# Rank products of the last attention step: another PSUM bank, and a later place in TensorE's queue

## The chip, the cores and the metric

The kernel runs on one core of a Trainium2 chip. The metric is device time in microseconds (us) of one execution. Time before the change: 861.25 us, the median of 3 runs (861.08 to 861.83). One more execution was taken with the hardware profiler; all rows below come from it.

## The reference, cut to what matters

The input x has 16 batches of 512 tokens of 256 numbers. Each token is layer-normalised (xn), and three things are added up: the token itself, a linear attention over its batch, and a mixture of experts.

```python
Q, K = elu(xn @ Wq.T + bq) + 1, elu(xn @ Wk.T + bk) + 1
V = xn @ Wv.T + bv
KV = einsum('bnd,bne->bde', K, V)
Z = einsum('bnd,bd->bn', Q, K.sum(axis=1) + 1e-6)
attn = (einsum('bnd,bde->bne', Q, KV) / Z[..., None]) @ Wo.T + bo
scores = sigmoid(xn @ gate_weight.T)          # 16 experts, best 4 out of the best 2 groups of 4
moe = sum over the 4 chosen experts e: weight[e] * (silu(xn @ expert_up[e]) @ expert_down[e])
shared = silu(xn @ shared_up) @ shared_down   # hidden size 512
out = x + attn + moe + shared
```

## The kernel before

Every product runs on TensorE as three fp32r products of high and low halves (`split3`, L316). The kernel has two stages.

**Attention steps.** A loop over the B = 16 batches `c` (TensorE's part L1356 to L1425). In each step TensorE makes keys and gate scores (banks A[0] to A[3]), queries (A[0], A[1]), the product of tokens and keys `m` (A[2]), its product with the folded output weight `p` (A[2], A[3], L1409), and the attention rows `c` (all four A banks, c_done). Between these it places the four quarters of the shared expert: `up(n)` into X[n % 2] (six products of 512 columns) and `down(n)` into Y (twelve products of 256 columns), where n = 4c to 4c + 3. ScalarE takes each `up` through silu (L619) and rounds it to its high half (L624); VectorE makes the low half (`hidden_low`, L996), and only then may `down` go. VectorE also does the routing: group scores, best experts and the mask of chosen experts (`mask_r`, L910). `rank_batch` (L1342 to L1348, six small products) then counts, for each token, how many tokens chose the same expert before it, and `route_slots` (L927 to L955) turns the ranks into rows of a DRAM table `rows_by_expert`. `route_chain` (L959 to L991) finishes the slots. GpSimd scatters each batch's tokens into that table with indirect transfers, 16 for a batch (`scatter_row` L491, `scatter_first` L497). Each of them stands in GpSimd's queue behind a wait on some event of TensorE.

In the steps 0 to 14 the ranks stand at the end of the step, in bank X[1]. In the last step (c = 15, `after` is False) the order is written out apart: the slots are wanted soon, since the plan of the expert stage hangs on them. There TensorE does `m`, the ranks into X[0], `down(n)`, a wait until VectorE has read the ranks (rank_read, set by L955), `up(n + 2)` into the same X[0], `down(n + 1)`, `p`, `up(n + 3)`, `c`, and the last two `down`. VectorE does in this order (L1166 ff.): `hidden_low(n)`, the routing up to the mask, `hidden_low(n + 1)`, the low half of `m` (L1181), `route_weights`, `route_slots`, the low half of the queries (L1006), `set_shape` of expert weights (L824), `hidden_low(n + 2)`, the low halves of `p` (L1018), `route_chain`, `count_units`, `hidden_low(n + 3)`, the attention rows (L1025, L1028), `set_low`, `plan_units`, `shared_sum` (L1012), `plan_rows` (ends at L1134). ScalarE does silu and rounding of n + 2 (L619, L624), `set_high` (L611, which waits for `set_shape`), the high halves of `p` (L688), and silu and rounding of n + 3.

**Expert stage.** The plan is a table of 143 units of 256 rows of one expert. SyncE waits for it (plan_ready), reads row numbers from it (L323) and loads each unit's rows (L425) and running sums (L435), seven and four units ahead; a load of rows can wait for the last batch's scatters (L424). TensorE turns the rows (L1445) and does the expert's up and down products, ScalarE silu, VectorE the weighting (L1256), and GpSimd scatters each unit's result with two indirect transfers (L574). Eight stores bring the final rows to the output.

Of the kernel before, what the change touches and what calls it, by code (L numbers as in the profile page):

```python
# [21 lines left out]
def attention_and_routed_ffn(  # L22
# [17 lines left out]
    B, S, D = x.shape  # L40
    E, _, I = expert_up.shape
    T = B * S
    KD = D // P
# [36 lines left out]
    with ExitStack() as ctx:  # L80
# [647 lines left out]
        def _(dve):  # L728
# [196 lines left out]
                return (c + 1) * S > CAP  # L925

            def route_slots(c):  # L927
                bank = X[0] if c == B - 1 else X[1]
                ranks = bank[:, 0:SUB * E].rearrange("p (s e) -> p s e", e=E)
                counts = bank[:, SUB * E:(SUB + 1) * E]  # L930
                V.tensor_copy(chain[0][:, :, LEFT], token_at[:, SUB * c:SUB * (c + 1)])
                dve.wait_ge(rank_done, c + 1)
                if may_overflow(c):
                    step(V.scalar_tensor_tensor(out=over_key[:, :], in0=counts, scalar=float(CAP), in1=over_key[:, :],
                                                op0=ALU.is_gt, op1=ALU.add))
                V.tensor_copy(so_far_at[:, c + 1], counts)
                slots = V.scalar_tensor_tensor(out=masked[:, :, :], in0=ranks, scalar=2.0,
                                               in1=region[:, 1].unsqueeze(1).to_broadcast([P, SUB, E]),
                                               op0=ALU.mult, op1=ALU.add)
                if not may_overflow(c):  # L940
                    slots.then_inc(rank_read, 1)
                    return
                settled()
                step(V.scalar_tensor_tensor(out=over_id[:, :], in0=over_key[:, :], scalar=float(E), in1=order[:, :],
                                            op0=ALU.mult, op1=ALU.add))
                settled()
                step(V.tensor_tensor(over_beats[:, :, :], over_id[:, :].unsqueeze(1).to_broadcast([P, E, E]),
                                     over_id[:, :].unsqueeze(2).to_broadcast([P, E, E]), ALU.is_gt))
                settled()
                step(V.tensor_reduce(over_id[:, :], over_beats[:, :, :], AX_X, ALU.add))  # L950
                settled()
                step(V.scalar_tensor_tensor(out=over_by[:, :], in0=over_id[:, :], scalar=float(2 * OVER_ROWS),
                                            in1=over_off[:, :], op0=ALU.mult, op1=ALU.add))
                settled()
                V.scalar_tensor_tensor(out=beyond[:, :, :], in0=ranks, scalar=float(CAP),  # L955
                                       in1=over_by[:, :].unsqueeze(1).to_broadcast([P, SUB, E]), op0=ALU.is_ge,
                                       op1=ALU.mult).then_inc(rank_read, 1)
# [315 lines left out]
        def _(pe):  # L1273
# [42 lines left out]
            def up(n, par):  # L1316
                if n < SH:
                    pe.wait_ge(set_lo, n + 1)
                wait(pe, silu_done, n - 1)
                e = n % SH  # L1320
                split3(X[n % 2][:, :],
                       [(ws[:, e, 0, h * I:(h + 1) * I], ws[:, e, 1, h * I:(h + 1) * I], xt_h[:, par, h, :],
                         xt_l[:, par, h, :]) for h in range(KD)]).then_inc(up_done, 1)
# [15 lines left out]
            def rank_batch(c, bank):  # L1339
                pe.wait_ge(mask_ready, c + 1)  # L1340
                wait(pe, counted_up, c)
                T_.matmul(bank[:, 0:SUB * E], earlier[:, :], mask_r[:, :, :].rearrange("p s e -> p (s e)"),  # L1342
                          start=True, stop=False, skip_group_check=True)
                T_.matmul(bank[:, 0:(SUB + 1) * E].rearrange("p (s e) -> p s e", e=E), ones_wide[:, :],
                          so_far[:, :].unsqueeze(1).to_broadcast([P, SUB + 1, E]), start=False, stop=False,
                          skip_group_check=True)
                for s in range(SUB):
                    last = T_.matmul(bank[:, (s + 1) * E:(SUB + 1) * E].rearrange("p (s e) -> p s e", e=E),  # L1348
                                     ones_wide[:, :],
                                     mask_r[:, s, :].unsqueeze(1).to_broadcast([P, SUB - s, E]),  # L1350
                                     start=False, stop=s == SUB - 1, skip_group_check=True)
                last.then_inc(rank_done, 1)

            for c in range(B):
                n = SH * c
                par = c % 2  # L1356
                after = c + 1 < B
                if c == 0:
                    pe.wait_ge(turned_lo, 3)
                pe.wait_ge(xt_lo, KD * (c + 1))  # L1360
                for s in range(SUB):
                    if s < 2:
                        wait(pe, attn_ready, SUB * (c - 1) + s + 3)
                    cols = slice(s * P, (s + 1) * P)
                    split3(A[s][:, 0:KG],
                           [(xt_h[:, c % 2, h, cols], xt_l[:, c % 2, h, cols], wkg_h[:, h, :], wkg_l[:, h, :])
                            for h in range(KD)]).then_inc(k_done, 1)
                if c == 0:
                    fold_output()
                else:  # L1370
                    down(n - 2)
                for h in range(KD):
                    pe.wait_ge(k_ready, SUB * c + h + 1)
                    cols = slice(h * P, (h + 1) * P)
                    split3(A[h][:, :],
                           [(wqT_h[:, d, cols], wqT_l[:, d, cols], xt_h[:, c % 2, d, :], xt_l[:, c % 2, d, :])
                            for d in range(KD)]).then_inc(q_done, 1)
                if c == 0:
                    up(n, par)
                else:  # L1380
                    down(n - 1)
                    pe.wait_ge(rank_read, c)
                up(n + 1, par)
                pe.wait_ge(k_lo, c + 1)
                pe.wait_ge(xr_lo, c + 1)
                for h in range(KD):
                    cols = slice(h * P, (h + 1) * P)
                    last = split3(A[2][:, h * D:(h + 1) * D],
                                  [(xr_h[:, s, cols], xr_l[:, s, cols], k_h[:, s, :], k_l[:, s, :])
                                   for s in range(SUB)])  # L1390
                last.then_inc(m_done, 1)
                if not after:
                    pe.wait_ge(silu_done, n + 1)
                    rank_batch(c, X[0])
                down(n)
                if not after:
                    pe.wait_ge(rank_read, c + 1)
                up(n + 2, par)
                down(n + 1)
                if after:  # L1400
                    turn_batch(c + 1)
                pe.wait_ge(m_lo, c + 1)
                if c == 0:
                    pe.wait_ge(folded_lo, 1)
                    pe.wait_ge(eps_ready, 1)
                    pe.wait_ge(consts_cast, 1)
                for h in range(KD):
                    cols = slice(h * P, (h + 1) * P)
                    T_.matmul(A[2 + h][:, 0:PW], ones_wide[:, :], eps_rows[:, :], start=True, stop=False)  # L1409
                    split3(A[2 + h][:, 0:PW],  # L1410
                           [(m_h[:, d, cols], m_l[:, d, cols], wvo_h[:, d, :], wvo_l[:, d, :])
                            for d in range(KD)], start=False).then_inc(p_done, 1)
                up(n + 3, par)
                pe.wait_ge(p_lo, KD * (c + 1))
                pe.wait_ge(q_lo, c + 1)
                for s in range(SUB):
                    if s >= 2 and after:
                        pe.wait_ge(xt_lo, KD * (c + 1) + s - 1)
                    cols = slice(s * P, (s + 1) * P)
                    split3(A[(s + 2) % SUB][:, 0:PW],  # L1420
                           [(q_h[:, d, cols], q_l[:, d, cols], p_h[:, d, :], p_l[:, d, :])
                            for d in range(KD)]).then_inc(c_done, 1)
                if after:
                    pe.wait_ge(silu_done, n + SH)
                    rank_batch(c, X[1])  # L1425
                if after:
                    up(n + SH, (c + 1) % 2)
# [78 lines left out]
```

## Time and profile before

| | us |
|---|---|
| median of 3 runs | 861.25 (861.08 to 861.83) |
| the profiled execution, its time | 863.48 |
| the profiled execution, its span from the first to the last instruction | 861.5 |
| GpSimd busy in the span | 575.7 (67%) |
| VectorE busy | 697.8 (81%) |
| TensorE busy | 743.8 (86%) |

The profile gives for each instruction its start and length on its engine, and for idle time what ended it. PE is a product on TensorE, PEld its weight load, DVE VectorE, ACT ScalarE, POOL GpSimd, SPq the queue of SyncE that issues transfers. Matmuls overlap: the start-to-start distance is what they cost. PEclk is TensorE's granted clock as a share of full speed (2.4 GHz). The last attention step lies between 411 and 446 us, the plan ends at about 459 us, the expert stage fills the rest.

### The profile page before, as it was taken

Reading aid. Unit: us, or ns where it says so; the run is one execution under the profiler, and the core shown is the slowest. Engines: PE = TensorE matmul, PEld = TensorE weight load, DVE = VectorE, ACT = ScalarE, POOL = GpSimd, SP = SyncE. Lnnn points to the kernel's source line nnn. Section 1 sums busy time; section 2 is a strip of 40 time slices with the busy share of each in tenths; the row PEclk is TensorE's granted clock in tenths of the full one; section 3 lists DMA queues with packets and bytes.
Section 4 is the critical chain, followed back from the end, with each engine's and each line's share of the span. In section 5 each row is a group of like instructions: output and inputs, shape, how many; then the busy total and the mean of one; then the engine's idle time right before and its main releaser. Section 6 shows DMA issues by size and latency. Waiting matters only on the chain.

```text
span 861.5 us, 19903 instructions
## 1 busy us (share of the span) xinstructions
PE 743.8 (86%) x5264; PEld 678.1 (79%) x5264; DVE 697.8 (81%) x2390; ACT 565.6 (66%) x1142; POOL 575.7 (67%) x581
## 2 busy tenths in 40 slices
PE   4999999999999999999864987878888887888940
PEld 4899999999999999999863877777777776777830
DVE  5989999999999999999974887778777877787850
ACT  4876677776678676677512776767766776776730
POOL 1046667766677766776655677777777777777770
PEclk9999999999999999999985999999999999999985
DMA  6145544555545534433326999999999999999999
GB/s 175 68 145 209 197 147 173 198 185 206 183 151 183 192 135 150 153 116 127 114 99 237 285 327 336 328 321 329 342 311 333 337 333 317 336 331 332 328 313 304
DMA packets 142317, 202.16 MB, mean 235 GB/s; under 512 B 16176, under 2 KB 117184, under 8 KB 142208
## 3 DMA queue, kind: packets, MB, share of 16 engines
q1 hardware_dynamic: 114144, 116.47, 43.5%
q0 software_dynamic: 28064, 84.43, 25.5%
q8 instruction: 45, 0.74, 0.4%
q14 instruction: 64, 0.52, 0.2%
HBM read 104.19 MB, written 105.04 MB: 243 GB/s over the span
## 4 chain that ended last, share of the span: by engine, by line
PE 52%; DMA 22%; DVE 9%; issue 6%; POOL 3%; SPq 2%; ACT 1%; DVEq 1%; POOLq 0%; ACTq 0%
PE bank_a L316 24%; PE bank_y L316 11%; PE bank_x L316 11%; DMA rows_by_expert<-xn,f_id 10%; DMA x_in<-rows_by_expert 6%; DMA xn<-rows_by_expert 5%; POOL rows_by_expert L574 3%; DVE xn L1256 2%; PE bank_a L1445 2%; PE bank_a L1289 2%; DVE hs_l L1267 1%; SPq L435 1%; PE bank_x L1348 1%; SPq L323 1%; ACT xt_h L698 1%
## 5 line engine op out<-in xcount | busy, mean ns | idle before, releaser
L574 POOL DMA_INDIRECT rows_by_expert<-xn,f_id x286 | 278.0, 972 | 96.1 <-issue 55.2
L491 POOL DMA_INDIRECT rows_by_expert<-xn,slots_now x192 | 193.2, 1006 | 112.8 <-issue 45.2
L698 ACT CAST xt_h<-bank_a 128x512 fp32r<-128x512 f32 x143 | 83.9, 586 | 70.7 <-PE bank_a L1445 64.2
L1244 DVE TENSOR_TENSOR xt_l<-bank_a,xt_h 128x512 fp32r<-128x512 f32 x143 | 98.1, 686 | 25.6 <-ACT xt_h L698 24.7
L316 PE MATMUL bank_y<-ws,hs_h 128*128 128x256 f32 x512 | 95.7, 284 | 1.4 <-DVE hs_l L996 1.4
L497 POOL DMA_INDIRECT rows_by_expert<-xn,slots_now x64 | 79.8, 1247 | 22.8 <-issue 13.6
L316 PE MATMUL bank_x<-xt_h,ws 128*128 128x512 f32 x256 | 93.3, 406 | 1.0 <-DVE beyond L955 1.0
L316 PEld LDWEIGHTS bank_y<-ws,hs_h 128*128 128x128 f32 x512 | 82.2, 191 | 4.5 <-DVE hs_l L996 1.6
L718 ACT ACTIVATE hid<-bank_x 128x256 f32<-128x256 f32 x143 | 54.8, 383 | 40.4 <-PE bank_x L316 37.4
L316 PE MATMUL bank_y<-ws,hs_l 128*128 128x256 f32 x256 | 73.1, 285 | 0.0
L1445 PE MATMUL bank_a<-ident,xn 128*128 128x128 f32 x288 | 47.8, 291 | 23.4 <-DMA xn<-rows_by_expert 22.6
L316 PE MATMUL bank_a<-we,hs_h 128*128 x288 | 63.0, 311 | 5.3 <-DVE hs_l L1267 1.9
L651 ACT ACTIVATE k_f<-bank_a,minus_one 128x256 f32<-128x256 f32 x64 | 30.4, 474 | 55.7 <-PE bank_a L316 53.9
L316 PE MATMUL bank_y<-we,hs_h 128*128 x284 | 61.2, 308 | 6.4 <-issue 3.9
L316 PE MATMUL bank_x<-xt_h,k_h 128*128 128x256 f32 x288 | 64.9, 287 | 1.9 <-DVE xt_l L1244 1.9
L1445 PE MATMUL bank_a<-ident,x_in 128*128 128x128 f32 x284 | 44.8, 280 | 23.5 <-DMA x_in<-rows_by_expert 23.3
L1256 DVE SCALAR_TENSOR_TENSOR xn<-bank_a,w,xn 128x256 f32<-128x256 f32 x144 | 62.5, 475 | 0.4 <-PE bank_a L316 0.3
L316 PE MATMUL bank_x<-xt_h,k_l_p 128*128 128x256 f32 x284 | 62.2, 282 | 0.0
L1256 DVE SCALAR_TENSOR_TENSOR xn<-bank_y,w,xn 128x256 f32<-128x256 f32 x142 | 61.6, 474 | 0.0
L1267 DVE TENSOR_TENSOR hs_l<-hid,hs_h 128x256 fp32r<-128x256 f32 x143 | 59.6, 417 | 0.7 <-ACT hs_h L723 0.7
L316 PEld LDWEIGHTS bank_a<-we,hs_h 128*128 128x128 f32 x288 | 45.6, 192 | 16.7 <-issue 15.7
L723 ACT CAST hs_h<-hid 128x256 fp32r<-128x256 f32 x143 | 58.5, 409 | 0.1
(279 smaller groups left out, 2387.6 us busy)
## 6 DMA issues: line engine op xcount, KB each, us to landing
xn<-rows_by_expert SPq DMA_DIRECT2D x215, 272.0 KB
x_in<-rows_by_expert SPq DMA_DIRECT2D x71, 272.0 KB
rows_by_expert<-spare SPq DMA_DIRECT2D x22, 544.0 KB, 5.4
x_in<-in_L_attn_x_dram SPq DMA_DIRECT2D x16, 512.0 KB, 3.9
out_dram<-rows_by_expert SPq DMA_DIRECT2D x8, 1024.0 KB, 13.9
rows_by_expert<-xn,f_id POOLq DMA_INDIRECT x286
rows_by_expert<-xn,slots_now POOLq DMA_INDIRECT x256
w_raw<-in_L_ffn_expert_up_dram SPq DMA_DIRECT2D x32, 64.0 KB
```

What stands on the lines that cost most here:

```text
L316: last = nc.tensor.matmul(dst, a, b, start=start and k == 0, stop=stop and k == n - 1, skip_group_check=mixed)
L491: G.indirect_dma_start(out=half_rows[:, :], in_=xn[:, c % NB, s, 0:RW], in_offset=None, out_offset=bass.IndirectOffsetOnAxis(ap=slots_now[ ...
L497: G.indirect_dma_start(out=by_expert[:, :], in_=xn[:, c % NB, s, :], in_offset=None, out_offset=bass.IndirectOffsetOnAxis(ap=slots_now[:, ...
L574: G.indirect_dma_start(out=half_rows[:, :], in_=f_y[u % YB][:, tile], in_offset=None, out_offset=bass.IndirectOffsetOnAxis(ap=f_id[:, u % ...
L651: S_.activation(k_f[:, s, :], A[s][:, 0:D], ACT.Exp, bias=minus_one[:, 0:1])
L698: S_.copy(f_h[u % 4], A[u % 2][:, :].rearrange("p (c s t) -> p c s t", c=KD, s=2)).then_inc(fx_hi, 1)
L718: S_.activation(f_hid[u % 2], X[u % 2][:, 0:UR], ACT.Silu).then_inc(fs_done, 1)
L723: S_.copy(f_hh[u % 2], f_hid[u % 2]).then_inc(fh_hi, 1)
L1244: V.tensor_tensor(f_l[u % 4], A[u % 2][:, :].rearrange("p (c s t) -> p c s t", c=KD, s=2), f_h[u % 4].bitcast(F32), ALU.subtract).then_inc ...
L1256: last = V.scalar_tensor_tensor(out=y, in0=f_dn[u % 2][tile][:, 0:D], scalar=w2[:, u % 4, tile:tile + 1], in1=y, op0=ALU.mult, op1=ALU.add)
L1267: V.tensor_tensor(f_hl[u % 2], f_hid[u % 2], f_hh[u % 2].bitcast(F32), ALU.subtract).then_inc(fh_lo, 1)
L1445: last = T_.transpose(A[u % 2][:, (2 * h + tile) * P:(2 * h + tile + 1) * P], f_rows[u % RB][:, tile, h * P:(h + 1) * P], ident[:, :])
```

## The change

In the last step the ranks go into A[0] in place of X[0]. A[0] held the queries until VectorE read them, so the ranks now wait for q_ready in place of silu_done. The ranks are issued behind `down(n)` and `up(n + 2)`, not ahead of them. The wait for rank_read no longer stands ahead of `up(n + 2)`; it stands ahead of the third of the four attention row products, which writes A[0]. `route_slots` reads A[0].

```diff
             def route_slots(c):
-                bank = X[0] if c == B - 1 else X[1]
+                bank = A[0] if c == B - 1 else X[1]
...
                 last.then_inc(m_done, 1)
+                down(n)
+                up(n + 2, par)
                 if not after:
-                    pe.wait_ge(silu_done, n + 1)
-                    rank_batch(c, X[0])
-                down(n)
-                if not after:
-                    pe.wait_ge(rank_read, c + 1)
-                up(n + 2, par)
+                    pe.wait_ge(q_ready, KD * (c + 1))
+                    rank_batch(c, A[0])
                 down(n + 1)
...
                 for s in range(SUB):
                     if s >= 2 and after:
                         pe.wait_ge(xt_lo, KD * (c + 1) + s - 1)
+                    if s == 2 and not after:
+                        pe.wait_ge(rank_read, c + 1)
```

## Rows read from the trace of the kernel before

**Rows 1.** The page, groups of instructions: busy, mean ns, idle before, what ended it.
```profile
L574 POOL DMA_INDIRECT rows_by_expert<-xn,f_id x286 | 278.0, 972 | 96.1 <-issue 55.2
```
**Rows 2.** The timeline of GpSimd (start, length, [idle before]).
```profile
476.85 0.98 POOL L574 DMA_INDIRECT rows_by_expert<-xn,f_id  x1 [9.26 <-PE bank_y L316]
```
**Rows 3.** The chain of waits, in order of time (start, length, what).
```profile
427.89 0.20 DVE mask_r L910
...
431.54 0.23 DVE beyond L955
...
459.49 0.50 SPq L323
```
**Rows 4.** The timeline of TensorE in the last attention step.
```profile
425.52 0.28 PE L316 MATMUL bank_a<-k_h,xr_l 128*128 128x256 f32 x1
428.19 0.27 PE L1342 MATMUL bank_x<-mask_r,earlier 128*128 128x64 f32 x1 [2.38 <-issue]
...
428.85 0.48 PE L316 MATMUL bank_y<-ws,hs_h 128*128 128x256 f32 x2
...
431.82 0.80 PE L316 MATMUL bank_x<-xt_h,ws 128*128 128x512 f32 x1 [1.00 <-DVE beyond L955]
```
**Rows 5.** The timeline of VectorE in the last attention step.
```profile
423.51 0.69 DVE L996 TENSOR_TENSOR hs_l<-hid,hs_h 128x512 fp32r<-128x512 f32 x1 [0.55 <-ACT hs_h L624]
...
429.86 0.16 DVE L931 COPY chain<-token_at 128x4 f32<-128x4 f32 x1
...
432.82 0.42 DVE L824 TENSOR_TENSOR w_raw<-w_raw,up_last 128x256 f32<-128x256 f32 x1
436.07 0.69 DVE L996 TENSOR_TENSOR hs_l<-hid,hs_h 128x512 fp32r<-128x512 f32 x1 [2.84 <-ACT hs_h L624]
438.44 0.43 DVE L1018 TENSOR_TENSOR k_l_p<-bank_a,k_l_p 128x258 fp32r<-128x258 f32 x1 [1.68 <-ACT k_l_p L688]
439.28 0.43 DVE L1018 TENSOR_TENSOR k_l_p<-bank_a,k_l_p 128x258 fp32r<-128x258 f32 x1 [0.41 <-ACT k_l_p L688]
...
443.47 0.16 DVE L1025 RECIPROCAL rz<-bank_a 128x2 f32<-128x2 f32 x1
...
450.14 1.22 DVE L1012 TENSOR_TENSOR xn<-bank_y,xn 128x1024 f32<-128x1024 f32 x1
```
**Rows 6.** The chain of waits in step 14: a down, an up, the attention rows.
```profile
399.57 1.54 PE bank_y L316 x12
401.11 1.39 PE bank_x L316 x6
...
407.92 2.87 PE bank_a L316 x24
```
**Rows 7.** The timeline of ScalarE in the last attention step.
```profile
434.79 0.60 ACT L619 ACTIVATE hid<-bank_x 128x512 f32<-128x512 f32 x1 [8.36 <-PE bank_x L316]
435.42 0.62 ACT L624 CAST hs_h<-hid 128x512 fp32r<-128x512 f32 x1
435.94 0.61 ACT L611 CAST we<-w_raw 128x512 fp32r<-128x512 f32 x1
438.04 0.38 ACT L688 CAST k_l_p<-bank_a 128x258 fp32r<-128x258 f32 x1 [1.48 <-PE bank_a L316]
```
**Rows 8.** Stretches: busy us (PE, PEld, DVE, ACT, POOL), PEclk, DMA share, GB/s.
```profile
34.00:36.00 2.00, 2.00 (x16) 1.86 (x15) 1.77 (x6) 1.31 (x3) 0.46 (x1) 1.00 0.00 0
430.00:432.00 2.00, 1.00 (x6) 0.71 (x5) 1.86 (x10) 0.00 (x0) 0.89 (x1) 0.50 0.01 2
470.00:475.00 5.00, 4.87 (x25) 4.88 (x26) 2.96 (x10) 2.90 (x8) 0.00 (x0) 0.56 1.04 348
```
**Rows 9.** TensorE's timeline: an idle stretch of step 0, two units' up products.
```profile
33.64 0.50 PE L316 MATMUL bank_y<-ws,hs_h 128*128 128x256 f32 x2 [1.36 <-DVE hs_l L996]
...
470.13 0.58 PE L316 MATMUL bank_x<-xt_h,k_h 128*128 128x256 f32 x1 [0.55 <-DVE xt_l L1244]
...
473.71 0.41 PE L316 MATMUL bank_x<-xt_h,k_l_p 128*128 128x256 f32 x1
```

## Prediction

> **What bounds the kernel now.** I read the page first, for what sets the pace of the long expert stage. GpSimd's 286 scatters at L574 are 278.0 us busy, with 96.1 us of idle time before them [rows 1]. Of that idle time 9.26 us stand before the first, at 476.85, which waits for TensorE's down product of the second unit [rows 2]. The rest is 278.0 + 96.1 - 9.26 = 364.8 us, 1.28 us for each scatter: one behind the other. So that stage should move as a block, and what counts is when it may begin.
>
> The chain of waits tells what it begins with. From the mask of chosen experts at 427.89, over the ranks' last reader at 431.54, the chain runs up to SyncE's first read of the plan at 459.49 [rows 3]. In TensorE's timeline I looked for holes on that stretch. The last product of `m` starts at 425.52; the ranks start at 428.19 after 2.38 us of idle time; `up(n + 2)` starts at 431.82 after another 1.00 us, waiting for VectorE to read X[0] [rows 4]. The low half of n, all that `down(n)` needs, was made at 423.51 [rows 5], so `down(n)` stood ready behind the ranks. VectorE's timeline shows what these holes cost there: after `set_shape` at 432.82 it idles 2.84 us for the rounding of n + 2, then 1.68 us and 0.41 us for the high halves of `p` [rows 5]. From 439.28 on VectorE goes through `route_chain`, attention rows and plan to L1134, and its timeline shows no wait for another engine on the way. So VectorE's path, not TensorE's, sets the plan, and only its idle time between 432.82 and 439.28 can be won: 2.84 + 1.68 + 0.41 = **4.93 us at most**.
>
> **The change part by part.** No instruction and no transfer is added or removed. In TensorE's queue the 12 products of `down(n)` and the 6 of `up(n + 2)` go past the 6 of the ranks, and two waits change places.
>
> TensorE. `down(n)` starts behind the last `m` product, at about 425.7. At step 14's prices, 1.54 us for a down and 1.39 us for an up [rows 6], all of `up(n + 2)` is issued by 428.6 and its result stands at about 428.8. Its bank X[0] is free and the queries in A[0] are read: ScalarE had been through the silu of n + 1 and the rounding of the queries by 434.79 - 8.36 = 426.43 [rows 7]. Then come the ranks: their mask is there at 427.89 + 0.20 = 428.09 [rows 3], so neither of their waits holds. They take 428.85 - 428.19 = 0.66 us [rows 4] and end at about 429.3, against 428.9 before. These 0.4 us cost nothing, as VectorE comes to `route_slots` only at 429.86 [rows 5]; without that cover they would delay all behind it by as much. So VectorE keeps its times up to the end of `set_shape`, 432.82 + 0.42 = 433.24.
>
> ScalarE. Its silu of n + 2 began at 434.79 and the rounding at 435.42 [rows 7]. Now they run at about 428.8 and 429.4. `set_high` is next in its queue, waits for `set_shape` and goes at 433.27; the high halves of `p` are queued behind it. Is `p` there by then? From the silu at 434.79 to the first half of `p` at 438.04 it took 3.25 us [rows 7]; from 428.8, with the ranks between, that gives 428.8 + 0.66 + 3.25 = 432.7. So ScalarE's queue decides: a cast of the size of `set_high` starts 435.94 - 435.42 = 0.52 us behind another, so the first half goes at 433.79, and with 0.38 us each they end at 434.17 and 434.55 [rows 7].
>
> VectorE. `hidden_low(n + 2)` follows `set_shape` with no wait, and ends at 433.9. The first low half of `p` starts at 434.19, the second at 434.57. Before, the second started at 439.28 [rows 5]: **4.7 us** earlier. 0.2 us of the ceiling of 4.93 stay as the wait for ScalarE, which is what is late next; behind it there is VectorE's own work alone.
>
> What hangs on TensorE behind it. The attention rows start at 435.05 and take 2.87 us at full clock [rows 6]; all are ready at 437.9, where VectorE wants the first two at 443.47 - 4.7 = 438.8. The wait for rank_read, now ahead of the third of them, was met at 431.8; the last down products are queued behind it. These end by 441, where `shared_sum` wants them at 450.14 - 4.7 = 445.4 [rows 5]. GpSimd's scatters of batch 14 wait for events of TensorE between `down(n)` and the last down; they come forward by some 2 to 6 us with these. SyncE's reload of raw expert weights waits for `set_low` and moves with VectorE. Nobody waits for either.
>
> From the plan on all moves by 4.7 us. The profiled execution's span of 861.5 becomes 856.8 and its time of 863.48 becomes 858.8. That execution stands 2.2 us above the median of 861.25; I keep that distance, so the median becomes 861.25 - 4.7 = **856.5 us**.
>
> **The clock.** TensorE's granted clock was 0.50 (1.2 GHz) from 430 to 432 us [rows 8], behind the hole of 2.38 us. The new order fills that hole and opens another. From the end of the ranks, a down (1.54), 14 products of `p` (14/24 of 2.87, 1.67) and an up (1.39) [rows 6] end at 433.9, and the attention rows start at 435.05: 1.15 us. A hole of 1.36 us ahead of the product at 33.64 left the clock at 1.00 [rows 8, 9], so I take full clock there. The other bound: an up went from 431.82 to the silu at 434.79, 2.97 us in place of 1.39, a factor of 2.1 [rows 4, 6, 7]. Attention rows would then take 6.0 us and both downs 3.2 us each, to 435.05 + 6.0 + 6.4 = 447.5. `shared_sum` wants them at 445.4: 2.1 us lost. That is the low clock's end of the range.
>
> The Trainium skill, "TensorE: Matmul & The Clock Gate", Part 1, says that the monitor behind this clock runs freely and does not start with the kernel. By it the return to full speed in the expert stage, between 470 and 475 us [rows 8], need not come forward with the work; the first units might run longer at half clock, or shorter. By rows the load has the same shape 4.7 us earlier, and the three runs lie within 0.75 us, which bounds what such shifts did so far.
>
> **The rivals.**
> First, the late last down: the clock falls in the new hole, and `shared_sum` with the plan behind it loses the 2.1 us worked out above: 861.25 - 4.7 + 2.1 = 858.7 us. For it: half clock was there in this very step. Against: the hole is half as long as the one that went before.
>
> Second, the gain meets a full DMA system. If bytes, not scatters, set the pace, what counts is the work done ahead of the stage. A scatter moves 128 x 272 x 4 = 139 KB in 1.28 us, 109 GB/s, against 348 GB/s in the stage [rows 8]. If GpSimd's last scatters of the attention stage came no earlier at all, 4.7 x 109 / 348 = 1.5 us would be given back: 858.0 us. For it: the DMA share is 1.04 in 470 to 475 us [rows 8]. Against: L574 goes at a pace of its own [rows 1].
>
> Third, **slower**: the expert stage begins at half clock as now and stays there longer. At half clock the up products of two units started 473.71 - 470.13 = 3.58 us apart [rows 9], against 2.55 us for GpSimd's two scatters: 1.03 us lost per unit. The gain is gone when 5 more units run at half clock, and with 7 the time is 861.25 - 4.7 + 7.2 = 863.8 us. For it: the return of the clock hangs on TensorE's load, and the stage starts thin. Against: the load has the same shape as before, and 7 units are 25 us. With 3 to 6 units it would be no change, about 861.
>
> Fourth, the change doesn't do what it says: another wait holds `up(n + 2)` where it was. Its waits are for the silu of n + 1, met by 426.4 [rows 7], and for its weights; I find none that could. It would be 861.2 us.
>
> **How the numbers follow.** The forecast, full clock and a rigid stage, has 0.72; its own range is 855.8 to 857.2, by the spread of the runs. The first rival has 0.08, the second 0.10, the third 0.03 for slower and 0.02 for no change, the fourth 0.02. A last 0.03 is an earlier return of the clock in the first units, worth the 1.03 us of one unit: 855.5. 0.2% is 1.7 us, about what a measurement of this kernel can tell from no change, so faster means below 859.5. Both first rivals are still faster: 0.72 + 0.08 + 0.10 + 0.03 = 0.93, same 0.04, slower 0.03. The range goes from 855.4 (the ceiling of 4.93 us with an early clock) to 858.7 (the first rival), and leaves out the last two rivals.
>
> **What would show it.** In the changed profile: `down(n)` right behind `m`; ranks at about 428.6; a hole on TensorE at 434 to 435 and none ahead of it; VectorE's second L1018 at 434.6; SyncE's first L323 at 454.8; GpSimd's first L574 at 472.1, and again 365 us for the block. Wrong would be a PEclk of 0.5 at 436 to 440, an L1018 behind 436, or a block of L574 that is longer by as much as it starts earlier.

## The result, and the profile after

The changed kernel takes 859.61 us (median of 20 runs, 856.65 to 862.46). The kernel before, run beside it, takes 862.50 us (20 runs, 860.71 to 865.35). The ratio of the runs is 0.9961, with a 95% interval of 0.9950 to 0.9972: **3.4 us less, between 2.4 and 4.3**. (The two medians are 2.9 us apart, inside that interval; gains are given by the ratio below.) The forecast was 4.7 us less, 856.5 us in a range of 855.4 to 858.7. So the direction is right, the size too large, and the measured time lies outside the range. Of the 3.1 us between 856.5 and 859.6, some 1.3 come from the base (the first three runs of before had a median of 861.25, all twenty 862.50), and the other 1.8 from the size of the gain (4.7 forecast, 2.9 between the medians).

The profiled execution of the changed kernel has a span of 856.1 us and a time of 858.13. Its page (section 1) and the group of GpSimd's unit scatters, which answers to [rows 1]:

```profile
PE 738.1 (86%) x5264; PEld 672.7 (79%) x5264; DVE 699.4 (82%) x2390; ACT 565.4 (66%) x1142; POOL 578.5 (68%) x581
...
L574 POOL DMA_INDIRECT rows_by_expert<-xn,f_id x286 | 279.3, 977 | 96.5 <-issue 50.5
```

TensorE's timeline in the last attention step, against [rows 4]. The columns are start, length, engine, line, operation and idle time ahead:

```profile
425.81 0.40 PE L316 MATMUL bank_x<-xt_h,ws 128*128 128x512 f32 x1
...
427.21 0.19 PE L1342 MATMUL bank_a<-mask_r,earlier 128*128 128x64 f32 x1
...
427.79 0.48 PE L316 MATMUL bank_y<-ws,hs_h 128*128 128x256 f32 x2
...
433.69 0.51 PE L316 MATMUL bank_a<-k_l_p,q_h 128*128 128x258 f32 x2 [1.16 <-DVE k_l_p L1018]
```

The last product of `m` starts at 424.26 in this execution, 1.26 us sooner than before, for reasons that lie ahead of the change; every comparison below counts from that product. `up(n + 2)` starts 1.55 us behind it, the ranks 2.95 us, with no hole. The one hole left is the 1.16 us ahead of the attention rows. ScalarE and VectorE, against [rows 7] and [rows 5]:

```profile
427.41 0.60 ACT L619 ACTIVATE hid<-bank_x 128x512 f32<-128x512 f32 x1 [2.24 <-PE bank_x L316]
...
431.95 0.62 ACT L611 CAST we<-w_raw 128x512 fp32r<-128x512 f32 x1 [3.30 <-DVE w_raw L824]
432.48 0.64 ACT L688 CAST k_l_p<-bank_a 128x258 fp32r<-128x258 f32 x2
```
```profile
431.84 0.69 DVE L996 TENSOR_TENSOR hs_l<-hid,hs_h 128x512 fp32r<-128x512 f32 x1
432.88 0.76 DVE L1018 TENSOR_TENSOR k_l_p<-bank_a,k_l_p 128x258 fp32r<-128x258 f32 x2 [0.36 <-ACT k_l_p L688]
```

ScalarE waits 3.30 us for `set_shape`, then goes straight on to both halves of `p`. VectorE's idle time on this path is down from 4.93 us [rows 5] to 0.36 us. From the last product of `m` to the end of the second L1018 (below: **the stretch**) it is 432.88 + 0.76 - 424.26 = 9.4 us (9.38); in the execution of before it was 439.28 + 0.43 - 425.52 = 14.2 us. That is 4.8 us, the forecast shift to a tenth. Yet the runs gained only 3.4 us. Either the expert stage gave something back, or the execution of before was not like the rest. The experiments separate these.

### The profile page after: what moved, and what is told of

Its sections match the earlier page's. It is cut to its first block, busy times and chain, and to the rows that moved or that the text cites. A ratio compares the mean times of both kernels' runs of the same rounds, so it can differ in the third digit from the quotient of the medians.

```text
span 856.1 us, 19902 instructions
## 1 busy us (share of the span) xinstructions
PE 738.1 (86%) x5264; PEld 672.7 (79%) x5264; DVE 699.4 (82%) x2390; ACT 565.4 (66%) x1142; POOL 578.5 (68%) x581
## 4 chain that ended last, share of the span: by engine, by line
PE 54%; DMA 23%; DVE 8%; issue 5%; SPq 3%; POOL 3%; ACT 1%; POOLq 0%; DVEq 0%; ACTq 0%
PE bank_a L316 24%; PE bank_x L316 12%; PE bank_y L316 11%; DMA rows_by_expert<-xn,f_id 11%; DMA x_in<-rows_by_expert 6%; DMA xn<-rows_by_expert 5%; POOL rows_by_expert L574 3%; PE bank_a L1445 3%; PE bank_a L1289 2%; SPq L435 1%; DVE xn L1256 1%; SPq L323 1%; DVE hs_l L1267 1%; ACT xt_h L698 1%; PE bank_x L1348 1%
## 5 line engine op out<-in xcount | busy, mean ns | idle before, releaser
L574 POOL DMA_INDIRECT rows_by_expert<-xn,f_id x286 | 279.3, 977 | 96.5 <-issue 50.5
L497 POOL DMA_INDIRECT rows_by_expert<-xn,slots_now x64 | 80.0, 1250 | 17.9 <-issue 14.2
L1445 PE MATMUL bank_a<-ident,x_in 128*128 128x128 f32 x284 | 45.2, 282 | 26.6 <-DMA x_in<-rows_by_expert 26.2
L1445 PEld LDWEIGHTS bank_a<-ident,x_in 128*128 128x128 f32 x284 | 31.4, 142 | 34.1 <-DMA x_in<-rows_by_expert 33.9
```

The costliest lines, as they stand in the source:

```text
L497: G.indirect_dma_start(out=by_expert[:, :], in_=xn[:, c % NB, s, :], in_offset=None, out_offset=bass.IndirectOffsetOnAxis(ap=slots_now[:, ...
L574: G.indirect_dma_start(out=half_rows[:, :], in_=f_y[u % YB][:, tile], in_offset=None, out_offset=bass.IndirectOffsetOnAxis(ap=f_id[:, u % ...
L1445: last = T_.transpose(A[u % 2][:, (2 * h + tile) * P:(2 * h + tile + 1) * P], f_rows[u % RB][:, tile, h * P:(h + 1) * P], ident[:, :])
```

## The experiments

**First set: base, bank and order.** Its kernels share an addition in SyncE's stream: the numbers read from the plan are compared with their bounds at run time. That made SyncE the bound of the expert stage: in the profile of c_before it waits 0.4 us for that stage's scatters, where it waited 62.1 us in before. All four take 968 to 972 us, so their attention steps can be read, but not their whole gain.

```diff
-                    table[i:i + 1, u // P, u % P:u % P + 4], engines=[engine], min_val=low, max_val=high,
-                    skip_runtime_bounds_check_because="the plan makes every entry, and makes it within these bounds")[1]
+                    table[i:i + 1, u // P, u % P:u % P + 4], engines=[engine], min_val=low, max_val=high)[1]
```


> The kernel before, with one addition that all experiments share: SyncE compares the numbers that it reads from the plan with their bounds at run time. It is the base of the others. SyncE has slack (it waited 62 us for scatters of the expert stage in the trace of before), so both theories expect 862.5 us, within 1.5. The plan is read (SyncE's first L323) at 459.5 us, or 36 us after the last query product, as before.

> The changed kernel with the same addition. Theory RIGID (the expert stage moves as a block with the plan): 4.7 us less than c_before. Theory GIVEN BACK (the plan comes 4.7 us sooner, and the expert stage, half bound by transfers, then takes 1 to 2 us more): 2.7 to 3.7 us less. Both expect the second L1018 of VectorE 4.7 us earlier after the last product of m than in c_before. If the stretch from the first read of the plan to the end differs from 402.0 and 402.5 us (before, after) by 1 us or more either way, that stretch is scattered by itself and one profile cannot tell the theories apart.

c_before took 972.00 us (6 runs), not 862: my expectation that SyncE had room was wrong. c_after took 968.85 us (6 runs). What matters is c_before's attention step. VectorE (one line number lower there: L1017 is L1018) and two windows:

```profile
433.57 0.69 DVE L995 TENSOR_TENSOR hs_l<-hid,hs_h 128x512 fp32r<-128x512 f32 x1 [1.57 <-ACT hs_h L623]
434.98 0.43 DVE L1017 TENSOR_TENSOR k_l_p<-bank_a,k_l_p 128x258 fp32r<-128x258 f32 x1 [0.71 <-ACT k_l_p L687]
435.82 0.43 DVE L1017 TENSOR_TENSOR k_l_p<-bank_a,k_l_p 128x258 fp32r<-128x258 f32 x1 [0.42 <-ACT k_l_p L687]
```
```profile
428.00:430.00 2.00, 1.31 (x11) 1.09 (x10) 1.90 (x12) 0.00 (x0) 0.41 (x1) 1.00 0.38 139
430.00:432.00 2.00, 1.41 (x6) 1.19 (x7) 1.93 (x5) 0.00 (x0) 0.54 (x1) 1.00 0.35 139
```

The same waits stand in the same places, but VectorE idles 1.57 + 0.71 + 0.42 = 2.70 us, not 4.93. The granted clock, the last but two of the numbers in a window, is 1.00 throughout, where [rows 8] had 0.50. The stretch is 11.9 us. c_after's is 9.4, as in the changed kernel. So the second L1018 comes 2.5 us earlier here, where both theories had 4.7.

Bank alone: ranks in A[0], but ahead of `down(n)`. The edit is shown against c_before.

```diff
-                bank = X[0] if c == B - 1 else X[1]
+                bank = A[0] if c == B - 1 else X[1]
...
                 if not after:
-                    pe.wait_ge(silu_done, n + 1)
-                    rank_batch(c, X[0])
+                    pe.wait_ge(q_ready, KD * (c + 1))
+                    rank_batch(c, A[0])
                 down(n)
-                if not after:
-                    pe.wait_ge(rank_read, c + 1)
                 up(n + 2, par)
...
+                    if s == 2 and not after:
+                        pe.wait_ge(rank_read, c + 1)
```


> Only the bank changes: the ranks go to A[0] but stay ahead of the down product, so the wait for rank_read goes and the wait for the mask stays. The hole of 2.4 us ahead of the ranks stays, the hole of 1.0 us ahead of the up product goes. My theory: VectorE's second L1018 comes 1.0 to 1.4 us earlier, the time falls by about 1.2 us. Rival (the bank is what matters): by 4 us or more.

It took 969.18 us (6 runs), 2.8 us under c_before. The stretch is 10.3 us in its profile, clock at 1.00: 1.6 us less than c_before, a little over the 1.0 to 1.4 expected, and 0.9 us short of what order and bank together give.

Order alone: ranks behind `down(n)` and `up(n + 2)`, but in X[1], with the wait for rank_read ahead of `up(n + 3)`. The edit is shown against c_after.

```diff
-                bank = A[0] if c == B - 1 else X[1]
+                bank = X[1]
...
                 if not after:
-                    pe.wait_ge(q_ready, KD * (c + 1))
-                    rank_batch(c, A[0])
+                    pe.wait_ge(silu_done, n + 2)
+                    rank_batch(c, X[1])
...
+                if not after:
+                    pe.wait_ge(rank_read, c + 1)
                 up(n + 3, par)
...
-                    if s == 2 and not after:
-                        pe.wait_ge(rank_read, c + 1)
```


> Only the order changes: the ranks come behind the down and the up product, but in X[1], and the up product of n + 3, which uses X[1] next, waits for rank_read. VectorE has read them by 431.8 us, and that up product would start at 432.2, so the wait costs nothing. My theory: same as c_after within 0.5 us, the second L1018 4.7 us earlier than in c_before. Rival (the free bank of the queries is needed): at least 1 us slower than c_after.

It took 968.12 us (6 runs), 3.9 us under c_before. The stretch is 9.4 us, that of c_after.

**Second set: the clock.** From here on SyncE's comparisons are gone; the numbers its waits read are masked instead, which changes none of them. One of the three places:

```diff
-  sp.wait_ge(added[k], four_from(mybir.EngineType.SP, 2 + k, u, PRIMED, PRIMED + 32 * UNITS))
+  sp.wait_ge(added[k], four_from(mybir.EngineType.SP, 2 + k, u, PRIMED, PRIMED + 32 * UNITS) & 8191)
```


> The kernel before; SyncE's comparisons of the first set are gone, and in their place the numbers that its waits read from the plan are masked with 8191, which changes none of them. Expected time 862 to 864 us. CLOCK theory (the clock falls behind the hole of 2.4 us in some executions and not in others): from the last product of m to the end of VectorE's second L1018 it is either 11.9 us with the clock at 1.00, or 14.2 us with 0.50, and nothing between. LOCAL theory (14.2 us was the rule, the first set was the exception because of its added work): 14.2 us.

> The same kernel once more, for a second look at which of the two lengths it has. CLOCK: 11.9 or 14.2 us again, by chance. LOCAL: 14.2 us.

Median 862.42 us (ratio to before 1.0007, interval 0.9987 to 1.0027) and 861.94 us (0.9993, 0.9974 to 1.0012): the mask costs nothing, and these serve as the base. Their stretches are 14.1 us and 12.2 us. So 14.2 us is not the rule, as LOCAL had it; but "nothing between" is wrong too, as the second is near the short length with a clock that was down from about 430.8 to 434.2 us.

> The changed kernel with the same mask. Both theories: 9.4 us on that stretch, whatever the clock does, as nothing on it waits for TensorE. CLOCK: 2.5 us less time than m_before where the clock stayed, 4.8 us less where it fell, 3.0 to 3.8 us in the median. LOCAL: 4.7 us less.

Median 858.66 us, ratio 0.9963 (0.9945 to 0.9981), stretch 9.4 us. That is 3.2 us less than before (1.6 to 4.7): in the middle of what CLOCK expected, while LOCAL's 4.7 lies at the edge.

In the last kernel of the set the order and the bank are those of before, and the holes are filled with products that nobody reads.

```diff
+            def fill(count):
+                for _ in range(count):
+                    T_.matmul(A[3][:, :], ws[:, 0, 0, 0:I], xt_h[:, (B - 1) % 2, 0, :], start=True, stop=True)
...
                 if not after:
+                    fill(10)
                     pe.wait_ge(silu_done, n + 1)
                     rank_batch(c, X[0])
                 down(n)
                 if not after:
+                    fill(3)
                     pe.wait_ge(rank_read, c + 1)
```


> The kernel before with its order and its bank, but with ten products of 512 columns into the idle bank A[3] in the hole ahead of the ranks and three ahead of the up product of n + 2. Their results are not used. They fill 2.3 of 2.4 us and 0.7 of 1.0 us, so TensorE has no hole over 0.4 us there. CLOCK: the stretch is 11.9 us (at most 0.3 more), the clock 1.00 throughout, and the time lies 2.5 us above m_after and at or below m_before. LOCAL: 14.2 us, since the waits are the same, and 4.7 us above m_after.

Median 860.78 us, ratio 0.9982 (0.9963 to 1.0001). By the runs alone it can't be told from before; what it shows is in its profile. The stretch is 11.9 us. The ranks start right behind the filling, 2.6 us behind the last `m` as they do in before (2.7), and not one wait has been taken away:

```profile
426.64 2.50 PE L1356 MATMUL bank_a<-xt_h,ws 128*128 128x512 f32 x10
429.13 0.27 PE L1342 MATMUL bank_x<-mask_r,earlier 128*128 128x64 f32 x1
...
431.32 0.86 PE L1356 MATMUL bank_a<-xt_h,ws 128*128 128x512 f32 x3
...
432.76 0.50 PE L316 MATMUL bank_x<-xt_h,ws 128*128 128x512 f32 x1 [0.58 <-DVE beyond L955]
```

**More profiles of both.** One execution each.

> The kernel before, with the mask. The stretch from the last product of m to the end of the second L1018 lies between 11.9 us (clock at 1.00 throughout) and 14.2 us (0.50 from some 2 us behind the hole). If the clock accounts for the measured gain, the mean over all looks lies at 12.5 to 13.0 us; at 14 us or more it would not.

> As the look before it, by chance anywhere from 11.9 to 14.2 us; over 11.9 us only where PEclk is under 1.00 between 428 and 438 us.

> The hole filled with products that nobody reads. CLOCK theory: 11.9 us and PEclk at 1.00 from 424 to 440 us, each time. If the clock falls here too, the hole is not what makes it fall.

> As filled_look2, a third look at the same kernel: 11.9 us on the stretch, PEclk at 1.00 throughout.

The stretches are 12.0 and 14.0 us for before, and 11.9 and 11.9 us for filled (times 860.72, 863.56, 858.54 and 861.34 us). Windows of the fourth profile of before, then of the third of filled:

```profile
428.00:430.00 2.00, 2.00 (x16) 2.00 (x17) 1.97 (x11) 0.00 (x0) 0.42 (x1) 0.83 0.61 224
430.00:432.00 2.00, 1.28 (x5) 0.97 (x5) 1.86 (x6) 0.00 (x0) 0.96 (x1) 0.50 0.00 0
432.00:434.00 2.00, 2.00 (x6) 1.54 (x5) 0.89 (x2) 0.00 (x0) 0.01 (x1) 0.50 0.35 139
434.00:436.00 2.00, 2.00 (x10) 1.91 (x10) 0.27 (x1) 1.52 (x3) 0.96 (x1) 0.50 0.00 0
```
```profile
428.00:430.00 2.00, 2.00 (x15) 1.68 (x14) 1.90 (x12) 0.00 (x0) 0.26 (x1) 1.00 0.39 141
430.00:432.00 2.00, 1.40 (x6) 1.05 (x6) 1.93 (x5) 0.00 (x0) 0.70 (x1) 1.00 0.34 139
432.00:434.00 2.00, 2.00 (x17) 1.92 (x16) 0.43 (x2) 1.51 (x3) 0.96 (x1) 1.00 0.00 0
```

In the first, the clock falls around 429 and is at 0.50 until 436. The six products of `up(n + 2)` take from 431.48 to 434.21 there, 2.73 us; in the other they take from 430.76 to 432.26, 1.50 us. All profiles together, counted from the last product of `m`:

| kernel | stretch, us | lowest PEclk in 2 us windows, 428 to 436 | plan ready (end of VectorE's L1231) | from there to the end |
|---|---|---|---|---|
| before | 14.2 | 0.50 | 33.9 | 402.0 |
| m_before | 14.1 | 0.50 | 33.8 | 401.7 |
| m_before_look4 | 14.0 | 0.50 | 33.7 | 402.6 |
| m_before_again | 12.2 | 0.50 | 31.9 | 403.0 |
| m_before_look3 | 12.0 | 0.50 | 31.7 | 402.9 |
| c_before | 11.9 | 1.00 | 31.6 | (SyncE-bound) |
| filled, three profiles | 11.9, 11.9, 11.9 | 1.00 | 31.6, 31.6, 31.6 | 403.1, 401.1, 403.3 |
| after | 9.4 | 1.00 | 29.3 | 402.5 |
| m_after | 9.4 | 1.00 | 29.3 | 403.6 |
| m_order | 9.4 | 1.00 | 29.4 | 402.4 |

The six profiles with the order of before have a mean stretch of 13.06 us, a little over the 12.5 to 13.0 expected. Against 9.4 that is a gain of 3.7 us in the mean (3.9 without c_before), and the runs have 3.4 (2.4 to 4.3). The clock falls in five of six. The sixth, c_before, is also the only one with SyncE's comparisons, and bank_alone, the other kernel with both the hole and the comparisons, kept its clock as well. So no run shows whether the clock is sometimes spared by chance or because of the comparisons. When it falls, what it costs depends on when: only 0.1 to 0.3 us where it is back before or soon after `up(n + 2)`, 2.1 to 2.3 us where that product, the down behind it and `p` meet it.

**Third set: the parts at full pace, a known delay, and one step more.**

> Only the bank changes (ranks in A[0], ahead of the down product), with the expert stage at its full pace. The hole of 2.4 us stays and the clock may fall behind it. CLOCK theory: the stretch from the last product of m to the end of the second L1018 is 10.3 us with the clock at 1.00 and up to 12.5 us where it falls; time 1.5 us below the kernel before. Rival (the bank is what matters): 9.4 us and 3 us below.

> Only the order changes (ranks behind the down and the up product, in X[1]), with the expert stage at its full pace. The stretch is 9.4 us as in m_after and the time is that of m_after, 3 us below the kernel before, within 1 us. Rival (the free bank is needed): over 1 us more on the stretch.

m_bank: median 861.06 us, ratio 0.9974 (0.9956 to 0.9993), stretch 13.3 us. So the rival's 9.4 us did not come. But it is 3.0 us over the 10.3 of bank_alone and more than the 12.5 I had expected at most: with the hole of 2.4 us kept, the clock fell at about 427.7 us in this profile, ahead of the ranks, and was at 0.50 until past 434. m_order: median 859.72 us, ratio 0.9951 (0.9931 to 0.9970), stretch 9.4 us. The order alone gives what the whole change gives; whether one is faster than the other the intervals can't tell. VectorE in the two, m_bank first:

```profile
435.92 0.69 DVE L996 TENSOR_TENSOR hs_l<-hid,hs_h 128x512 fp32r<-128x512 f32 x1 [3.02 <-ACT hs_h L624]
437.32 0.43 DVE L1018 TENSOR_TENSOR k_l_p<-bank_a,k_l_p 128x258 fp32r<-128x258 f32 x1 [0.71 <-ACT k_l_p L688]
```
```profile
433.51 0.68 DVE L996 TENSOR_TENSOR hs_l<-hid,hs_h 128x512 fp32r<-128x512 f32 x1
434.55 0.76 DVE L1018 TENSOR_TENSOR k_l_p<-bank_a,k_l_p 128x258 fp32r<-128x258 f32 x2 [0.36 <-ACT k_l_p L688]
```

The delay, to see whether the expert stage moves as a block:

```diff
   products_low(c)
+  for _ in range(12):
+      plan(V.memset(k_f[:, :, :], 0.0))
+      planned()
   route_chain(c)
```


> m_after with 12 clearings of 1024 numbers a row (about 1.1 us each, some 13 us in all) on VectorE between the low halves of p and route_chain, so that the plan comes late by a known amount d, read from its profile. RIGID theory (the expert stage moves as a block with the plan): the time is that of m_after plus d, within 1 us. GIVEN BACK theory (the stage takes up about a quarter of a shift): m_after plus 0.75 d, some 3 us less.

The group of the added clearings in its profile:

```profile
L1190 DVE MEMSET k_f<- 128x1024 f32 x12 | 10.9, 912 | 3.2 <-DVE k_f L1190 3.1 <-issue 0.2
```

They are 10.9 us busy and 3.2 us idle, and the plan comes 43.7 - 29.3 = 14.4 us later than in m_after. From the plan to the end its profile has 402.3 us, so in this execution nothing is taken up. In the runs the median is 872.38 us (6 runs), 13.7 us above m_after, which ran in another set; by the ratios to before, 1.0094 (1.0074 to 1.0114) and 0.9963, it is 11.3 us. RIGID expects 14.4, GIVEN BACK 10.8. The medians favour the first and the ratios the second, so the runs are inconclusive. It is the last column of the table that speaks: 402.4 us in the mean for the five profiles of before and 402.8 for after, m_after and m_order, a difference smaller than their scatter of 1.2 to 1.3 us.

The further step, on top of m_after:

```diff
                 hidden_high(n + 2)
-                set_high(c + SH - 1)
                 if after:
+                    set_high(c + SH - 1)
...
+            set_high(SH + E - 2)
             set_high(SH + E - 1)
...
                     queries_split(c)
-                    set_shape(c + SH - 1)
                     hidden_low(n + 2)
...
                     attention_rows(c)
-                    set_low(c + SH - 1)
                     plan_units()
...
             plan_rows()
-            set_shape(SH + E - 1)
+            set_shape(SH + E - 2)
+            set_low(SH + E - 2)
             dve.wait_ge(plan_turned, 1)
...
             V.tensor_copy(packed, packed_f).then_inc(plan_ready, 1)
+            set_shape(SH + E - 1)
             set_low(SH + E - 1)
```


> m_after with two more steps taken off the path to the plan: set_shape and set_low of the expert weights that stand among VectorE's last attention step move behind the plan's table, into the time in which it waits for TensorE to turn it; the halves of p no longer queue behind set_high on ScalarE. VectorE loses 0.35 + 0.60 us of work ahead of the plan and 0.36 us of wait. Expected: the plan's table is ready 0.8 to 1.3 us earlier, of which 0.2 to 0.5 us come back as the new steps outlast that wait; the time 0.5 to 0.9 us below m_after. Rival: SyncE's load of the last weights, which now comes between set_low and the first unit, delays the units by 1 us or more, and the time rises.

Median 860.48 us (7 runs), ratio 0.9958 (0.9939 to 0.9978): neither faster nor slower than m_after (858.66, 0.9963) by anything that can be told. The plan is ready 28.1 us behind the last `m`, 1.2 us sooner than in m_after, but from there to the end it takes 405.8 us. Its VectorE:

```profile
456.58 0.43 DVE L825 TENSOR_TENSOR w_raw<-w_raw,up_last 128x256 f32<-128x256 f32 x1 [3.92 <-DMA up_last<-in_L_ffn_expert_up_dram]
457.69 0.69 DVE L831 TENSOR_TENSOR we<-w_raw,we 128x512 fp32r<-128x512 f32 x1 [0.68 <-ACT we L611]
461.08 0.17 DVE L1242 COPY w<-xn 128x2 f32 x1 [2.70 <-issue]
```

VectorE now waits 3.92 us for the last raw weights, which stand ahead of the first unit in its queue. The unit starts at 461.08, 8.4 us behind the plan's table (452.50 + 0.17) and 36.5 us behind the last `m`; in the changed kernel it was 458.17, 4.6 us behind 453.58 and 33.9 us behind the last `m`. So the delay of the units that the rival expects came, 2.6 us of it, by way of VectorE's queue; that the time rises with it the runs do not show.

## Why the prediction was wrong, point by point

**The removed hole and its effect on VectorE: right in mechanism, mis-sized as the kernel's usual cost.** The prediction summed VectorE's idle time as 2.84 + 1.68 + 0.41 = 4.93 us at most and took 4.7. These are the idle times of one execution in which the clock was at 0.50 from 430 us on. At full clock they are 1.57 + 0.71 + 0.42 = 2.70 us, and the change gains 11.9 - 9.4 = 2.5. The rest, up to 2.3 us (4.8 - 2.5), is what the half clock costs, and it varies from execution to execution (0.1 to 2.3 us in the table). filled shows it without the change: same order, bank and waits, holes filled, stretch 11.9 us in three profiles of three.

**The step that failed** is the term of 4.7 us, read from one execution and subtracted from the median ("I keep that distance, so the median becomes 861.25 - 4.7"). For that execution it is right: the stretches differ by 4.8 us. As the kernel's usual gain it is too large: the mean over the profiles is 3.7, the runs have 3.4. The prediction saw the clock at 0.50 and priced low clock behind the new hole as a bound, but did not ask what the sum would be if the old hole had not brought the clock down, or for less long. Its own rows said that much of the sum was the clock's: an up with ScalarE behind it took 2.97 us where its price for an up at full clock was 1.39 [rows 6]. The profiles give the parts: of VectorE's three waits the one behind `up(n + 2)` is 2.84 us at half clock and 1.57 at full, the one behind `p` 1.68 and 0.71, and the last 0.41 and 0.42.

**ScalarE's queue as the new limit: right.** `set_high` waited for `set_shape` and the halves of `p` came behind it; VectorE's remaining wait is 0.36 us, where 0.2 were forecast.

**Clock in the new hole: right.** The hole was 1.16 us, 1.15 forecast, and the clock stayed at 1.00 through the attention rows in after, m_after and m_order. So the first rival's 2.1 us did not come. The windows around the hole in after:

```profile
432.00:434.00 2.00, 0.84 (x5) 0.41 (x4) 1.61 (x6) 1.97 (x5) 1.70 (x2) 1.00 0.28 105
434.00:436.00 2.00, 2.00 (x19) 2.00 (x18) 1.82 (x13) 0.27 (x1) 0.33 (x2) 1.00 0.19 70
```

**A rigid expert stage: right within what the profiles tell.** SyncE's first read of the plan came at 453.61; the forecast of 454.8, less the 1.26 us that this execution was early, is 453.5. GpSimd's first unit scatter came at 469.63, 1.2 us sooner than the forecast corrected in the same way (470.9), as the clock was back early here: 0.63 in the mean of 460 to 465, where before it was still 0.56 in 470 to 475 [rows 8].

```profile
460.00:465.00 5.00, 3.95 (x19) 3.56 (x20) 1.78 (x5) 2.20 (x6) 1.44 (x2) 0.63 1.02 376
```

By the rule of the Trainium skill named ahead ("TensorE: Matmul & The Clock Gate", Part 1: the monitor behind the clock runs freely), such a return need not follow the work. The trace agrees: from 465 to 470 the mean granted clock is 1.00 in after, 0.55 in m_after and 0.50 in m_order, though their plans are ready within 1.7 us of each other (453.6, 454.8 and 455.2); GpSimd's first unit scatter comes 16.1, 17.5 and 17.9 us behind the plan in the three. It agrees for the fall as well: in the order of before at full pace the clock fell at different points between 427 and 431 us. The three runs' spread of 0.75 us, which the prediction held against it, was too few runs: 20 of them spread over 4.6 us.

The early start was not kept. The block of scatters took 279.3 + 96.5 - 7.9 = 367.9 us instead of 364.8, and from the plan to the end it was 402.5 us, against 402.0 before. One wait of 1.88 us in the block, ahead of the scatter at 754.71, was for VectorE to make the unit's row numbers (L1250); what made VectorE late there is not shown. Waits of that kind stand in profiles of either order (0.90 us in m_before_look4, 1.32 in m_after, none in m_order), so they are no sign of the second rival (a full DMA system). Its 1.5 us are not there: from the plan to the end the new order takes 0.4 us more in the mean, which is within the scatter.

**The base.** 861.25 us was a median of three runs; twenty had 862.50. The forecast time carries that error of 1.25 us in full. With 862.50 as its base the same forecast would be 857.8, in a range up to 859.95 that holds the measured 859.6: it took the base and the oversized gain together to leave the range. Its lower end is off by 0.1 as well: 861.25 - 4.93 - 1.03 is 855.3, not 855.4.

## What to carry to other kernels

A hole on TensorE that others wait behind costs its own length and, if the clock falls behind it, the slower products after it, and here the second part changed from execution to execution. When a profile shows half clock behind the hole that an edit removes, sum the gain twice, at either clock (here 2.5 and 4.8 us), and put the forecast between them. A cheap test of which part is which is to fill the hole with products that nobody reads.

## What the runs showed that I had not expected

- In all six profiles at full pace that keep the hole of 2.4 us (five of before, and m_bank) the clock fell at its end or behind it, and in both that keep it with SyncE's comparisons (c_before and bank_alone) it did not; why is open. Among the five of before the stretch had 12.0 to 14.2 us. With the hole filled the fall was seen in none of three.
- The kernel's scatter of some 3 us between executions arises almost wholly before the first step and in the last one. In two profiles of before that are 3.1 us apart at the last product of `m` (424.1 and 427.2 us; m_before_look3 and m_before_again), ScalarE makes its second table load (L614) at 25.84 and 28.06 us. From one step's last `m` product to the next it is 28.0 us the first time and 26.1 to 26.2 the thirteen times after, in both; the last interval is 26.2 and 27.1. What differs in the start was not tried.
- Comparing each number of the plan with its bounds on SyncE cost 972.0 - 862.5 = 109.5 us, for some 715 numbers (143 units with five each) about 0.15 us each.
